# Two attention groups at a time: 64-row products of both first, value products two steps behind, exponents in a ring of six

## What was changed

Scores are split into their 64-row part (`high_scores`) and the rest (`low_scores`). TensorE takes two groups at a time: both 64-row parts, both rests, then the value products of the two groups before those in the buffers. ScalarE takes two exponents in a row and then the other work of both groups. The ring has six slots. Some of the interleaved work stands a few groups later, keys are stacked in two halves, and the second load of keys waits for the end of the first layer's products. The arithmetic is the same.

```diff
-    RING = 4
+    RING = 6
...
-        KEY_LOW_AT, VALUE_LOW_AT = (5, 7, 9, 11), (13, 15, 17, 21)
+        KEY_LOW_AT, VALUE_LOW_AT = (5, 7, 9, 11), (15, 18, 21, 22)
...
+                    if c == 1:
+
+                        sp.wait_ge(gat_done, MU)
                     sp.dma_start(k_s, x2_v[c]).then_inc(k_in, 16)
...
-                def scores(G):
+                def high_scores(G):
                     h, g = G // GROUPS, G % GROUPS
-                    keys = kT[h // 2 % 2][:, h % 2, :]
                     if g == 0:
                         pe.wait_ge(qT_ready, h + 1)
                         pe.wait_ge(kT_in, (h // 2 + 1) * 8 * 16)
                     need(pe, e_ready, G - 1)
...
+                def low_scores(G):
...
+                def scores(G):
+
+                    for J in (G, G + 1):
+                        high_scores(J)
+                    for J in (G, G + 1):
+                        low_scores(J)
...
                 scores(0)
-                scores(1)
-                for G in range(AG + 1):
+                for G in range(0, AG + 2, 2):
                     if G + 2 < AG:
                         scores(G + 2)
-                    if G > 0:
+                    if G:
+                        weigh(G - 2)
                         weigh(G - 1)
...
-                for G in range(AG + 1):
-                    if G < AG:
-                        exponent(G)
-                    if G == 2:
-                        square_others()
-                    c, s = G // (2 * GROUPS) + 1, G % (2 * GROUPS)
-                    if G > 0 and G % GROUPS == 1:
-                        if G > GROUPS:
-                            outputs(G // GROUPS - 1)
...
+                for G in range(0, AG, 2):
+                    exponent(G)
+                    exponent(G + 1)
+                    for J in (G, G + 1):
+                        c, s = J // (2 * GROUPS) + 1, J % (2 * GROUPS)
+                        if J == 2:
+                            square_others()
+                        if J > GROUPS and J % GROUPS == 3:
+                            outputs(J // GROUPS - 1)
...
-                        if s in (12, 14, 16, 18):
-                            value_high(c, (s - 12) // 2)
...
+                            if s in (13, 15, 17, 19):
+                                value_high(c, (s - 13) // 2)
```

More of the change, by code:

```diff
@@ L470, in load_v, with stack_keys @@
                     sp.dma_start(v_s, v_v[c]).then_inc(v_in, 16)
[L472 to L477, removed]
+                def stack_keys(c, k):
+                    done = c * PIECES + (k + 1) * PIECES // 2
+                    sp.wait_ge(k_hi, done)
+                    sp.wait_ge(k_lo, done)
+                    if c == 1 and k == 0:
                         sp.wait_ge(gat_done, MU)
-                    if c > 1:
+                    if c > 1 and k == 0:
                         sp.wait_ge(s_ready, (c - 1) * 2 * GROUPS)
-                    half = N // 2
+                    cols = slice(k * N // 2, (k + 1) * N // 2)
                     for e in range(2):
@@ L484, in stack_keys @@
                         for part, upper in ((khi, 0), (klo, 1)):
[L485 to L488, removed]
+                            to = slice((k ^ upper) * F, (k ^ upper) * F + F)
+                            sp.dma_start(kT[c % 2][to, e, cols], part[rows, cols]).then_inc(kT_in, 16)
                 def load_w(later):
@@ L514, in _ @@
                 load_src(7)
+                stack_keys(0, 0)
                 load_v(0)
-                stack_keys(0)
+                stack_keys(0, 1)
                 for c in range(1, PAIRS):
@@ L519, in _ @@
                     load_v(c)
-                    stack_keys(c)
+                    for k in range(2):
+                        stack_keys(c, k)
                 for r in range(SUB):
@@ L688, in scores @@
                     need(pe, e_ready, G - 1)
+                    for k in range(2):
+                        jt = g + k * GROUPS
+                        rows = slice(k * F, (k + 1) * F)
+                        nc.tensor.matmul(
+                            psS[G % 2][:, k * IB : (k + 1) * IB], kT[h // 2 % 2][rows, h % 2, jt * P : (jt + 1) * P], qT[rows, h % 2, k, :],
+                            start=True, stop=False,
+                        )
+                def low_scores(G):
+                    h, g = G // GROUPS, G % GROUPS
                     if G in (0, 2):
@@ L696, in scores @@
                         jt = g + k * GROUPS
[L697 to L703, removed]
                         dst = psS[G % 2][:, k * IB : (k + 1) * IB]
                         last = nc.tensor.matmul(
-                            dst, keys[:, jt * P : (jt + 1) * P], qT[:, h % 2, 1 - k, :], start=False, stop=not mask_on_pe(G)
+                            dst, kT[h // 2 % 2][:, h % 2, jt * P : (jt + 1) * P], qT[:, h % 2, 1 - k, :], start=False, stop=not mask_on_pe(G)
                         )
@@ L786, in _ @@
                 scores(0)
-                scores(1)
-                for G in range(AG + 1):
+                for G in range(0, AG + 2, 2):
                     if G + 2 < AG:
                         scores(G + 2)
-                    if G > 0:
+                    if G:
+                        weigh(G - 2)
                         weigh(G - 1)
-                    c, s = G // (2 * GROUPS) + 1, G % (2 * GROUPS)
[L794 to L808, removed]
+                    for J in (G, G + 1):
+                        c, s = J // (2 * GROUPS) + 1, J % (2 * GROUPS)
+                        if J == 4:
+                            turn_norms(1)
+                        if J == 6:
+                            turn_norms_back(1)
+                        if s == 8 and G < AG:
+                            turn_queries(2 * c - 1)
+                        if c < PAIRS:
+                            if s in (5, 7, 9, 11):
+                                key_norms(c, (s - 5) // 2)
+                            if s == 15:
+                                turn_key_norms(c)
+                            if s == 17:
+                                turn_key_norms_back(c)
+                            if s == 24:
+                                turn_queries(2 * c)
             @block.scalar
@@ L1003, in _ @@
                 query_copy(0)
-                for G in range(AG + 1):
-                    if G < AG:
-                        exponent(G)
-                    if G == 2:
-                        square_others()
-                    c, s = G // (2 * GROUPS) + 1, G % (2 * GROUPS)
-                    if G > 0 and G % GROUPS == 1:
-                        if G > GROUPS:
-                            outputs(G // GROUPS - 1)
[L1013 to L1019, removed]
-                        if s in (12, 14, 16, 18):
-                            value_high(c, (s - 12) // 2)
[L1022 to L1025, removed]
+                for G in range(0, AG, 2):
+                    exponent(G)
+                    exponent(G + 1)
+                    for J in (G, G + 1):
+                        c, s = J // (2 * GROUPS) + 1, J % (2 * GROUPS)
+                        if J == 2:
+                            square_others()
+                        if J > GROUPS and J % GROUPS == 3:
+                            outputs(J // GROUPS - 1)
+                        if s == 12:
+                            query_copy(2 * c - 1)
+                        if c < PAIRS:
+                            if s in (2, 4, 6, 8):
+                                key_high(c, (s - 2) // 2)
+                            if s in (3, 5, 7, 9):
+                                key_square(c, (s - 3) // 2)
+                            if s in (13, 15, 17, 19):
+                                value_high(c, (s - 13) // 2)
+                            if s == 21:
+                                query_high(c)
+                            if s == 28:
+                                query_copy(2 * c)
                 outputs(LAST)
@@ L1413, in _ @@
                         masked(G)
-                    if G > GROUPS and G % GROUPS == 3:
+                    if G > GROUPS and G % GROUPS == 5:
                         h = G // GROUPS - 1
@@ L1422, in _ @@
                         largest_norms(1)
-                    if G == 4:
+                    if G == 6:
                         norms_over_rows(1)
-                    if G == 6:
+                    if G == 8:
                         norms_in_place(1)
@@ L1433, in _ @@
                             value_low(c, VALUE_LOW_AT.index(s))
-                        if s == 22:
+                        if s == 23:
                             query_low(c)
-                        if s == 16:
+                        if s == 17:
                             key_norms_over_rows(c)
-                        if s == 18:
+                        if s == 20:
                             key_norms_in_place(c)
```

## The program it belongs to

```python
# x: the first layer's output (4096, 512); x2, v inputs; adj masks pairs
q = x.reshape(n, 8, 64).transpose(1, 0, 2) * 64 ** -0.5
k = x2.reshape(n, 8, 64).transpose(1, 0, 2)
vv = v.reshape(n, 8, 64).transpose(1, 0, 2)
scores = jnp.einsum('hnd,hmd->hnm', q, k)
scores = jnp.where(adj > 0, scores, -9e15)
attn = jax.nn.softmax(scores, axis=-1)
out = jnp.einsum('hnm,hmd->hnd', attn, vv)
x = _layernorm(x + out.transpose(1, 0, 2).reshape(n, -1))
```

## Baseline

| what | before |
|---|---|
| median time, 3 runs | 554.95 us (554.85 to 556.5) |
| the profiled execution's time | 559.14 us |
| its span, slowest core (5) | 557.6 us |
| spans of the 8 cores | 544.7 to 557.6 us |
| TensorE matmuls busy | 484.5 us, 87% |
| VectorE busy | 485.7 us, 87% |
| ScalarE busy | 418.6 us, 75% |
| exponents (L932) from 330 to 530 us | 102, mean 1120 ns, 44.7 us idle before them |
| low parts (L1259) from 330 to 530 us | 102, mean 1230 ns |
| TensorE's wait for low parts (L723 for L1259) from 330 to 530 us | 4.1 us in 7 waits |
| TensorE busy from 460 to 480 us | 19.65 us, granted clock 1.00 |
| exponents two apart, with splitting of keys between them | start at 424.50 and 428.39 us |

### Profiler output for the unedited kernel

The page is one execution under the profiler, slowest core; times in us unless marked ns, Lnnn a source line. Parts: engine busy times, 40 slices in busy tenths (PEclk is TensorE's granted clock), DMA queues, the critical chain, the costliest instruction groups (busy, mean ns, idle before and its releaser), DMA issues.

```text
span 557.6 us, 18209 instructions; the slowest of 8 cores (544.7 to 557.6 us)
## 1 busy us (share of the span) xinstructions
PE 484.5 (87%) x7362; PEld 384.6 (69%) x7362; DVE 485.7 (87%) x601; ACT 418.6 (75%) x538; POOL 36.1 (6%) x46
## 2 busy tenths in 40 slices
PE   1779889999999998766467999999999999999991
PEld 1679879999999997766444656666565656656551
DVE  1555899999999997999379999789997999899996
ACT  2366789999999899999249686698667976566650
POOL 2000000000000000000020003010211002020200
PEclk9789999999999999798789899999999999999997
DMA  7976863000000130029302496004650060000002
GB/s 182 290 249 165 290 216 107 5 21 2 22 22 4 34 140 22 1 79 248 133 0 80 104 237 190 2 2 108 199 149 2 1 153 2 1 1 3 2 1 75
DMA packets 32113, 49.41 MB, mean 89 GB/s; under 512 B 1304, under 2 KB 18712, under 8 KB 31520
## 3 DMA queue, kind: packets, MB, share of 16 engines
q1 hardware_dynamic: 32032, 48.26, 30.6%
HBM read 38.80 MB, written 1.06 MB: 71 GB/s over the span
## 4 chain that ended last, share of the span: by engine, by line
PE 45%; DVE 21%; issue 16%; ACT 11%; DMA 5%; DVEq 1%; SPq 1%; POOLq 0%; POOL 0%; ACTq 0%
PE bank L705 8%; PE bank L723 8%; PE bank L592 7%; PE bank L698 5%; DVE mask_space L1259 5%; ACT mask_space L855 5%; DMA mask_space<-in_xT 5%; PE bank L709 4%; PE bank L625 4%; PE bank L727 4%; PE bank L618 4%; DVE mask_space L1068 3%; ACT mask_space L932 2%; DVE mask_space L1252 2%; DVE mask_space L1082 2%
## 5 line engine op out<-in xcount | busy, mean ns | idle before, releaser
L932 ACT ACTIVATE mask_space<-bank,shift 128x1024 f32<-128x1024 f32 x128 | 142.9, 1119 | 58.5 <-PE bank L709 44.6
L1259 DVE TENSOR_TENSOR mask_space<-mask_space 128x1024 f16<-128x1024 f32 x128 | 153.4, 1228 | 15.0 <-ACT mask_space L932 9.1
L855 ACT ACTIVATE mask_space<-src_space,dst_up 128x512 fp8e4<-128x512 f32 x224 | 141.1, 713 | 0.0
L625 PE MATMUL bank<-mask_space 128*128 128x65 f16 x1408 | 124.0, 202 | 10.6 <-issue 6.4
L618 PE MATMUL bank<-mask_space 128*128 128x130 f16 x1344 | 110.2, 222 | 11.5 <-DVE mask_space L1082 7.2
L723 PE MATMUL bank<-x_hi_space,mask_space 128*128 128x129 f16 x1024 | 106.6, 221 | 8.0 <-DVE mask_space L1259 7.4
L723 PEld LDWEIGHTS bank<-x_hi_space,mask_space 128*128 128x128 bf16 x1024 | 92.1, 98 | 30.5 <-issue 19.1
L727 PE MATMUL bank<-x_hi_space,mask_space 128*128 128x65 f16 x1024 | 103.2, 193 | 0.0
L592 PE MATMUL bank<-w_space,x_hi_space 128*128 128x128 f16 (+1 forms) x1024 | 95.2, 226 | 6.5 <-DVE w_space L1281 4.1
L625 PEld LDWEIGHTS bank<-mask_space 128*128 128x128 fp8e4 x1408 | 91.1, 103 | 11.3 <-issue 11.3
L727 PEld LDWEIGHTS bank<-x_hi_space,mask_space 128*128 128x128 f16 x1024 | 90.7, 98 | 11.7 <-issue 0.3
(11 more groups left out here) (137 smaller groups left out, 535.5 us busy)
## 6 DMA issues: line engine op xcount, KB each, us to landing
mask_space<-in_xT SPq DMA_DIRECT2D x8, 1024.0 KB, 13.8
hp_space<-in_x2T SPq DMA_DIRECT2D x4, 2048.0 KB, 11.3
hp_space<-in_v SPq DMA_DIRECT2D x4, 2048.0 KB, 10.3
adj_space<-in_adjT SPq DMA_DIRECT2D x5, 1024.0 KB, 7.5
x_lo_space<-x_lo_space SPq DMA_DIRECT2D x16, 256.0 KB, 6.3
mask_space<-x_lo_space SPq DMA_DIRECT2D x16, 256.0 KB, 4.8
X<-in_adjT SPq DMA_DIRECT2D x3, 1024.0 KB, 7.3
src_space<-src_scratch SPq DMA_DIRECT2D x8, 256.0 KB, 4.0
```

Of the source, the lines that this page charges most:

```text
L625: last = nc.tensor.matmul(to[:, at : at + F1], rows, both[:, o, :], start=(first and o == 0), stop=(m == UNITS - 1), skip_group_check=True,)
L855: last = act.activation(steps[:, n % STEPS, t * IB : (t + 1) * IB], src_bc[:, h % 2, :], ACT.Relu, bias=dst_up[:, jt, h : h + 1], scale=ST ...
L932: act.activation(E[:, G % RING, :], psS[G % 2], ACT.Exp, bias=shift[:, h : h + 1], scale=SCALE).then_inc(e_ready, 1)
L1259: nc.vector.tensor_tensor(plo[:, G % RING, :], E[:, G % RING, :], Ehi[:, G % RING, :], ALU.subtract).then_inc(plo_done, 1)
```

## On the chip

The edit saved 1.3% of the run time.

| what | before | after |
|---|---|---|
| median time | 555.73 us, 4 runs | 549.56 us, 4 runs |
| ratio of after to before | | 0.9871, 95% interval 0.9826 to 0.9917 |
| span of the profiled execution, slowest core | 557.6 us (core 5) | 547.6 us (core 6) |
| from that core's first exponent of the second layer to its end | 268.7 us | 263.9 us |
| TensorE's waits in that layer on core 6, for low parts | 7.4 us | 0.6 us |

The kernel is 1.3% faster.

What follows compares the result with a forecast made beforehand. The prediction took the second layer to be bound by TensorE's issue in a middle stretch, by ScalarE in three stretches and VectorE in the last two heads. It summed 555 - 3.7 + 0.7 = 552 us, range 545 to 559.

Steps and rivals of the forecast that it cites:

- Merging spares at least 0.10 us per pair of groups leaving the 64-row shape, and as much entering it: TensorE, second layer: one shape change fewer per two groups, at least 0.10 us leaving, an estimated equal amount entering.
- the chain through two exponents is 3.72 us: Second layer: from one even group's last score product through two exponents to the next even group's, 3.72 us.
- 3.72 against 3.92 for two groups now; 37 pairs of which 0.1 us each: Second layer, some 37 of 64 pairs: two groups take 3.72 us instead of 3.92, expected gain 0.1 us each.
- the 3.7 us of the forecast: Second layer: total gain expected from some 37 pairs of groups at 0.1 us each.
- The lag takes away the waits for low parts, already part of that gain: Second layer: value products two steps behind and six slots remove 4.1 us of waits in 200, within the 3.7 us.
- the stretch of 200 us: Span in which the forecast counted 4.1 us of value products' waits for low parts.
- Three stretches stay bound by ScalarE: Second layer: three stretches remain limited by ScalarE, with keys interleaved at 3.89 us for two groups.
- The last two heads gain nothing and may lose 0.7 us: End of second layer: VectorE repeats every 3.67 us; fourteen pairs may lose 0.05 us each, about 0.7.
- The strongest way to the other side: Second layer: longer exponent chain or bunched ScalarE work costs 0.1 us per 64 pairs, 561 us; slower overall had chance 0.24.
- The net of -3 us: Whole kernel: 555 us less 3.7 gained plus 0.7 lost, giving 552 us.

## Looking back

### Why the prediction was right in direction, and where its sum went wrong

The main cause of the measured 1.3% is that value products two steps behind the scores in place of one (the lag), together with the copy of a head's sums put behind the fourth group of the new head, take away stalls: one in the middle of the first head and those at the changes of heads. With the lag, the ring of six and that place of the copy alone, groups still one at a time, the kernel took 548.99 us, a ratio of 0.9896 (0.9858 to 0.9935). With the same lag but the copy one group earlier it took 554.31 us, 1.0007. The change in the order of transfers brought the smaller rest: alone it gave 0.9965 (0.9940 to 0.9989), 1.9 us. The two ratios multiply to 0.986, so all the rest of the change, merged products and exponents in pairs above all, brought about nothing within these intervals.

Point by point:

- "Merging spares at least 0.10 us per pair of groups leaving the 64-row shape, and as much entering it": right. Two pairs of 64-row products took 0.54 us to the next 128-row product where one had taken 0.33, and one 0.12 us entry falls away: 0.24 us of TensorE's work.
- "The two score buffers now come free together, and the chain through two exponents is 3.72 us": the mechanism was right, the size 0.06 short. Regular pairs repeated every 3.78 us, with ScalarE idle for 1.66 us and TensorE waiting for exponents 13.6 us in the second layer (2.2 before).
- "3.72 against 3.92 for two groups now; 37 pairs of which 0.1 us each": this step failed. 3.92 was the mean pitch with all stalls in it; an undisturbed pair took 3.76 us before, so the chain gives a regular pair nothing. With the merging undone in the kernel after, the ratio to before was the same, 0.9868 against 0.9871. Heads 1, 3 and 5 did gain 1.0 to 1.5 us each, near the 3.7 us of the forecast in sum, but from their changes and not from their regular pairs.
- "The lag takes away the waits for low parts, already part of that gain": the waits went, from 7.4 to 0.6 us, but they are a main part of the gain, not a part of a regular one. The longest, 1.96 us in the middle of the first head, lay outside the stretch of 200 us in which the forecast had counted 4.1. And the forecast did not see that ScalarE, too, was stuck at each change of heads: the copy stood in its queue and waited 1.2 to 1.7 us for the old head's value products. Uncoupling the copy from the value products in the kernel before (it read a constant tile, so that those heads' results are left out), all else as it was, gave 0.9948, 2.9 us.
- "Three stretches stay bound by ScalarE": heads 2 and 4 kept 31.8 us, so nothing was won there. The stall at their start went, about 1 us, and as much was given back later in the same heads, where work of both groups stands behind two exponents (pairs of 4.4 and 4.3 us against 3.9 and 3.8). In the first heads, which hold the third stretch, there was a gain: heads 0 and 1 together took 64.3 us in place of 66.3.
- "The last two heads gain nothing and may lose 0.7 us": head 6 lost 0.6 us, and from its first exponent to the end of the span both kernels took the same, 73.8 and 73.6 us. In the kernel after without merging, and in the one with only lag and copy moved, it was 73.8 us each on the mean of the cores; with the lag alone it was 74.4, and 76.6 with the kernel after and its value products one group earlier. VectorE was busy for about 65 us of these 74 before and after; that VectorE bounds this part is argued from this and was not isolated.
- The transfers were not in the sum at all. They moved the start of the second layer about 2 us earlier. Which wait in the first layer they shorten stays open.
- The strongest way to the other side, 0.1 us more per pair for 561 us, did not come, though the chain was indeed longer than summed. How near it lay shows the kernel after with value products one group earlier and the copy two groups earlier: 564.34 us, 1.0198, because the copy of a head's sums then stood behind the first two exponents and waited 3.27 us, and TensorE's clock fell behind some of these waits.

The net of -3 us was less than half of what was measured, -6.2 us by the medians and -7.2 by the ratio: the regular gain that it counted was nil, and the stalls and the transfers, which it did not count as items of their own, brought all. That the time fell into the stated range, in the forecast direction, is therefore in good part luck.

### What to carry to other kernels

Compare a new cycle with the undisturbed cycle of before, not with a mean that holds the stalls; the difference between the two is its own item, and here all but the 1.9 us of the transfers came from it. When an engine that works in the order given serves two loops, place the rare step (here the copy of a head's sums) by what it waits for: a longer lag of what it waits for, with this step moved no further than the lag, bought nothing (554.31 us), and one group further it bought 1% (548.99 us). Merging work on one engine can lengthen the ring through the buffers by as much as it saves (0.24 us saved per pair, the pair at 3.78 us against 3.76). To put the wait for the second buffer behind work that needs only the first gave the same ratio here, 0.9868 against 0.9871.

### What the runs showed of the hardware that was not expected

- Four 64-row products in a row took 0.54 us to the next 128-row product, two took 0.33. The two more cost 0.21 us, so about 0.12 us of each is the price of leaving the shape, and it is paid once per run of such products, not per pair.
- Two exponents of 1.11 us in a row were recorded as 2.12 us and started 1.01 us apart. The lengths of heads 2 to 6 agreed within 0.1 us over the eight cores before, and so they did after, while the cores' starts spread by 12 and 9 us; there a difference of half a microsecond in one head can be read from a single execution.
- Head 0 differed by 1.4 to 1.7 us between the cores of one execution, by whether the granted clock fell to 0.50 behind a wait of TensorE. It fell on four cores before and on four after; cores with the same waits (1.96 us before; 1.08 and 0.61 us after) differed in this. One such fall cost the second layer 0.7 us before (268.7 against 268.0) and 1.7 after (263.9 against 262.2). With the lag and the place of the copy alone it fell on no core.
